# Two graph layers on eight cores: the first tile of x comes in two halves of its columns

## Chip, cores and metric

The kernel runs on the 8 cores of one Trainium2 chip. The metric is the device time in microseconds of the slowest core. Nothing is exchanged between the cores: each computes all of the first layer and its own 64 of the 512 output columns of the second (the host rolls the columns so that a core's own ones come first).

## What is computed

`x` is 2048 x 512, `adj` is 2048 x 2048, the weight 512 x 512. Cut to what matters:

```python
h = relu(layernorm(x))
x = x + (adj @ (h @ weight) + bias)
h = relu(layernorm(x))
s = (adj + adj.T) * 0.5
s = s + eye(N); deg = sum(s, axis=1); dinv = where(deg > 0, deg ** -0.5, 0)
x = x + (adj @ (dinv[:, None] * s * dinv[None, :])) @ h
```

## The kernel before

**Tiles.** x lies in SBUF as 16 tiles of 128 rows x 512 columns (`xb`). The transpose of adj is read in 4 blocks of 512 columns (index b), each in 8 groups (index g) of 256 rows, that is two tiles of 128 rows side by side: 128 partitions x 1024 numbers, 512 KB. Step s = 8b + g multiplies group g of block b with two tiles of h. TensorE works on products of float32 split into a high and a low part: three matmuls (lines 373 to 375) for each product, with `h_hi`, `h_lo`, `a_hi`, `a_lo`.

**Step 0 is different.** It starts before anything can be split: it takes h's tiles 0 and 1 whole (`h_plain`) and adj_t's group 0 unsplit (`a_raw`), with one float32 matmul for each product, which the profile shows as two records (line 388). Eight products make the step: for k = 0 and 1 (tile of h and half of the group) the four column pieces c = 0 to 3 of 128. Ahead of c = 0 TensorE waits for half k of the group (`first_in[k]`) and for `plain_ready`. Before step 0 TensorE runs 32 warm-up matmuls on the identity (line 438).

**Loads.** All loads go out on SP's queue in the order in which they are written: x's tile 0 (line 254), tile 1, the first half of adj_t's group 0 (line 258), tile 2, tile 3, the second half, group 1 (line 231), and then pairs of x's tiles (line 270) and groups in turn. Group 3 takes the buffer of group 0, so its load waits on SP until step 0 is done, and so does all that is queued behind it.

**Layer norm of the first tiles.** VectorE runs bn_stats on 512 columns (line 657) and bn_aggr (line 663), then writes the negated mean (line 669). ScalarE takes the root of variance + eps (line 570) and centres with relu (line 535, x to `h_raw`). VectorE takes the reciprocal (line 679) and refines it (lines 684 and 690) to `rstd` (line 692). For tiles 0 and 1 ScalarE then scales `h_raw` by `rstd` into `h_plain` (line 578); for tiles 2 and up it writes `h_hi` (line 541) and VectorE `h_lo` (line 697). `h_raw` and `h_plain` lie in the buffer `sum_raw`, and the trace shows them by that name.

**Order.** Each engine runs its instructions in the order in which they are written, and a wait on a semaphore holds all that is behind it. On ScalarE the order is: root 0, centre 0, scale 0, root 1, centre 1, scale 1, root of tiles 2 and 3, centre 2, split of group 1 (line 529), h_hi of tile 2, and so on. On VectorE the refinement of tile 0 is interleaved with bn_stats of tile 1; then come the refinement of tile 1, bn_stats of tiles 2 and 3, their refinement, the low part of group 1 (line 653) and h_lo of tile 2, with which step 1 can begin. Much later ScalarE copies `h_plain` into `h_hi` for tiles 0 and 1, behind a wait on `plain_ready` (lines 600 to 602).

Of the kernel before, what the change touches and what calls it, by code (L numbers as in the profile page):

```python
# [7 lines left out]
ALU = mybir.AluOpType  # L8
ACT = mybir.ActivationFunctionType

CORES = 8
P = 128
N, D = 2048, 512
# [43 lines left out]
def build_program():  # L57
    nc = bass.Bass("TRN2", target_bir_lowering=False)
# [8 lines left out]
    x_tiles = x.rearrange("(t p) d -> t p d", p=P)  # L67
# [5 lines left out]
    def sb(name, shape, dt=FP32):  # L73
        nonlocal at
        v = nc.alloc_sbuf_tensor_at(name, shape, dt, offset=at).ap()
        at += -(-4 * int(np.prod(shape[1:])) // 32) * 32
        return v
# [15 lines left out]
    xb = sb("xb", [P, NT, D])  # L93
# [5 lines left out]
    stats = sb("stats", [P, 2, 6])  # L99
    mv = sb("mv", [P, NT, 2])  # L100
# [5 lines left out]
    rstd = sb("rstd", [P, NT])  # L106
    neg_mean = sb("neg_mean", [P, NT])
# [9 lines left out]
    h_raw = sum_raw[:, 4:6, :].rearrange("p h (t d) -> p (h t) d", d=D)  # L117
    h_plain = sum_raw[:, 8, :].rearrange("p (t d) -> p t d", d=D)
# [8 lines left out]
    with nc.psum_tensor("acc", [P, 8, 512], FP32) as acc, nc.Block() as block:  # L127
# [6 lines left out]
        def bank(b, c):  # L134
            return RING[(BT * b + c) % len(RING)]

        sem = nc.alloc_semaphore
        first_in = [sem(f"first_in{k}") for k in range(GK)]
        x_in = [sem(f"x_in{i}") for i in range(len(HEAD))]
        x3_in = sem("x3_in")  # L140
        w_in, bias_in = [sem(f"w_in{c}") for c in range(ND)], sem("bias_in")
        raw_in = [sem(f"raw_in{i}") for i in range(RAWS)]
# [7 lines left out]
        chain = sem("vector_chain")  # L150
        table_fed = sem("table_fed")
        var_ready, mean_ready, root_ready, rstd_ready = \
            sem("var_ready"), sem("mean_ready"), sem("root_ready"), sem("rstd_ready")
        plain_ready = sem("plain_ready")
# [28 lines left out]
        def split_count(t):  # L183

            return t - 1 if t >= 2 else NT - 1 + t
# [38 lines left out]
        def _(sp):  # L224
# [28 lines left out]
            def load_x_tile(t, landed):  # L253
                sp.dma_start(xb[:, t, :], x_tiles[t, :, :]).then_inc(landed, 16)  # L254
# [2 lines left out]
                cols = slice(k * BW, (k + 1) * BW)  # L257
                sp.dma_start(a_raw[:, 0, cols], adj_t[0, 0, :, cols]).then_inc(first_in[k], 16)

            load_x_tile(0, x_in[0])  # L260
            load_x_tile(1, x_in[1])
            load_first(0)
            load_x_tile(2, x_in[2])
# [38 lines left out]
            for b in (1, 2):  # L302
                n, t = NG * b, BT * b
# [67 lines left out]
        def _(pe):  # L371
            def three(dst, wh, wl, mh, ml, first, last):
                nc.tensor.matmul(dst, wh, mh, start=first, stop=False)  # L373
                nc.tensor.matmul(dst, wh, ml, start=False, stop=False)  # L374
                return nc.tensor.matmul(dst, wl, mh, start=False, stop=last)  # L375

            def layer1(b, g):
                s = NG * b + g
                if s > 0:
                    pe.wait_ge(a_lo_ready, s)  # L380

                def part(c, k):
                    t, m, n = GK * g + k, slice(c * P, (c + 1) * P), slice(k * BW, (k + 1) * BW)
                    if s == 0:
                        if c == 0:
                            pe.wait_ge(first_in[k], 16)
                            pe.wait_ge(plain_ready, k + 1)
                        return nc.tensor.matmul(acc[:, bank(b, c), :], h_plain[:, k, m], a_raw[:, 0, n],  # L388
                                                start=t == 0, stop=False)
                    if c == 0 and (b == 0 or g == 0):  # L390
                        pe.wait_ge(h_lo_ready, split_count(t))
                    if t == 0 and BT * b + c >= len(RING):
                        pe.wait_ge(x1_ready, BT * b + c - len(RING) + 1)
                    return three(acc[:, bank(b, c), :], h_hi[:, t, m], h_lo[:, t, m], a_hi[:, s % 2, n], a_lo[:, s % 2, n],
                                 t == 0, t == NT - 1)

                if g < NG - 1:
                    for k in range(GK):
                        for c in range(ND):
                            ins = part(c, k)  # L400
                    ins.then_inc(step_used, 1)
                else:
                    for c in range(ND):
                        for k in range(GK):
                            ins = part(c, k)
                        ins.then_inc(t_done, 1)
# [116 lines left out]
        def _(act):  # L523
# [7 lines left out]
            def center(i, t):  # L531
                act.wait_ge(mean_ready, i + 1)
                if t >= 6:
                    act.wait_ge(h_lo_ready, split_count(t - 4))
                nc.scalar.activation(h_raw[:, t % 4, :], xb[:, t, :], ACT.Relu, bias=neg_mean[:, t:t + 1])\
                  .then_inc(centered, 1)
# [30 lines left out]
            def root_head(i):  # L567
                c0, c1 = HEAD[i]
                act.wait_ge(var_ready, i + 1)
                nc.scalar.activation(rt[:, 1, c0:c1], mv[:, c0:c1, 1], ACT.Sqrt, bias=eps[:, :])\  # L570
                  .then_inc(root_ready, 1)

            for t in range(2):
                root_head(t)
                center(t, t)
                act.wait_ge(centered, t + 1)
                act.wait_ge(rstd_ready, t + 1)
                nc.scalar.activation(h_plain[:, t, :], h_raw[:, t, :], ACT.Copy, scale=rstd[:, t:t + 1])\
                  .then_inc(plain_ready, 1)
            root_head(2)  # L580
            center(2, 2)
            split_a(1)
# [4 lines left out]
            for i in range(3, len(HEAD)):  # L587
                c0, c1 = HEAD[i]
# [9 lines left out]
                if i >= len(HEAD) - ND:  # L598
                    split_w(i - len(HEAD) + ND)
            for t in range(2):  # L600
                act.wait_ge(plain_ready, t + 1)
                nc.scalar.copy(h_hi[:, t, :], h_plain[:, t, :]).then_inc(h_hi_ready, 1)

            for b in range(1, NB):
# [35 lines left out]
        def _(dve):  # L640
            steps = [0]

            def noted(ins):
                steps[0] += 1
                ins.then_inc(chain, 1)
                return steps[0]
# [9 lines left out]
            def bn_stats(t):  # L656
                return noted(nc.vector.bn_stats(stats[:, t % 2, :], xb[:, t, :]))  # L657

            def end_stats(i, bn):
                c0, c1 = HEAD[i]  # L660
                dve.wait_ge(chain, bn)
                for t in range(c0, c1):
                    ins = nc.vector.bn_aggr(mv[:, t, :], stats[:, t % 2, :])  # L663
                    if t == c1 - 1:
                        ins.then_inc(var_ready, 1)
                    else:
                        noted(ins)
                dve.wait_ge(var_ready, i + 1)
                nc.vector.tensor_scalar(neg_mean[:, c0:c1], mv[:, c0:c1, 0], -1.0, None, ALU.mult)\
                  .then_inc(mean_ready, 1)  # L670
# [66 lines left out]

            noted(nc.vector.memset(eps[:, :], EPS))
            nc.vector.memset(gscale[:, 0:1], 1.0).then_inc(table_fed, 1)
            dve.wait_ge(x_in[0], 16)  # L740
            end_stats(0, bn_stats(0))
            end_stats(1, end_rstd(0, HEAD[1]))
            end_rstd(1)
            dve.wait_ge(x_in[2], 16)
# [99 lines left out]
            for b in range(1, NB):  # L844
                n, t = NG * b, BT * b
# [68 lines left out]
            for m in range(2):  # L914
                scale = half_dinv.rearrange("p (h i) -> p i h", h=2)[:, BT * m:BT * (m + 1), :]
# [30 lines left out]
```

## Time and profile before

| | us |
|---|---|
| median of 3 runs | 294.37 |
| lowest, highest | 294.06, 295.74 |
| the profiled execution | 294.42 |
| its span on the slowest core (core 2) | 292.8 |
| spans of the 8 cores | 291.9 to 292.8 |
| TensorE busy | 286.8 (98%) |
| VectorE busy | 164.5 (56%) |
| ScalarE busy | 74.1 (25%) |

A profile is one execution, and times in it are from the first instruction of a core. The chain that ended last is followed back from the last instruction to what released each step. Idle time in front of an instruction is put down to the semaphore that came last. A matmul is pipelined, so its own duration is longer than the distance between two matmuls. Idle time of an engine that is not the bottleneck costs nothing.

### The profile page before, as it was taken

What the parts mean: (1) busy time and instruction counts of PE and PEld (TensorE: products, weight loads), DVE (VectorE), ACT (ScalarE), POOL (GpSimd) and SP (SyncE); (2) the same over time, 40 slices, a digit from 0 to 9 for tenths busy, and PEclk for the clock granted to TensorE, in tenths of its full rate; (3) what the DMA queues carried; (4) which work ended last, traced back from release to release, by engine and by line L of the source; (5) the groups of instructions that cost most, each with busy time, mean ns of one, the idle gap of its engine ahead of it and who ended that gap; (6) DMA issues with size and microseconds to landing.
All of it is one profiled execution on the core that took longest, in us unless ns stands there. A gap on an engine that the chain in (4) does not pass through costs nothing.

```text
span 292.8 us, 4345 instructions; the slowest of 8 cores (291.9 to 292.8 us)
## 1 busy us (share of the span) xinstructions
PE 286.8 (98%) x1400; PEld 208.4 (71%) x1400; DVE 164.5 (56%) x358; ACT 74.1 (25%) x112; POOL 15.8 (5%) x18
## 2 busy tenths in 40 slices
PE   7899999999999999999999999999999999999995
PEld 7478788888875867888678588888588887343453
DVE  3598999999681455688303827786416756310100
ACT  3667886501121122102202123011112120100101
POOL 0000000000006000000006000000024000000000
PEclk9999999999999999999999999999999999999999
DMA  5959999999965997781279899519999999990001
GB/s 119 346 156 297 347 247 344 333 297 326 323 197 149 291 348 207 267 260 50 96 197 290 285 258 288 166 49 291 322 320 326 330 329 322 337 316 30 20 18 38
DMA packets 23158, 69.76 MB, mean 238 GB/s; under 512 B 2272, under 2 KB 5472, under 8 KB 23136
## 3 DMA queue, kind: packets, MB, share of 16 engines
q1 hardware_dynamic: 23136, 69.48, 75.9%
q8 instruction: 12, 0.20, 0.3%
q14 instruction: 10, 0.08, 0.2%
HBM read 68.94 MB, written 0.52 MB: 237 GB/s over the span
## 4 chain that ended last, share of the span: by engine, by line
PE 90%; DMA 5%; DVE 2%; issue 1%; SPq 0%; ACT 0%; DVEq 0%; ACTq 0%
PE acc L373 23%; PE acc L374 22%; PE acc L375 22%; PE acc L429 10%; PE acc L485 9%; PE acc L388 2%; DMA a_raw<-adj_t 2%; DMA xb<-x 2%; PE acc L460 1%; DVE h_lo L697 1%; DVE a_lo L653 0%; SPq L254 0%; DVE stats L657 0%; ACT h_hi L541 0%; DVE mv L663 0%
## 5 line engine op out<-in xcount | busy, mean ns | idle before, releaser
L373 PE MATMUL acc<-a_hi,h_hi 128*128 128x512 f32 x248 | 97.6, 394 | 0.2 <-DVE h_lo L697 0.2
L374 PE MATMUL acc<-a_lo,h_hi 128*128 128x512 f32 x248 | 96.7, 390 | 0.0
L375 PE MATMUL acc<-a_hi,h_lo 128*128 128x512 f32 x248 | 96.6, 390 | 0.0
L373 PEld LDWEIGHTS acc<-a_hi,h_hi 128*128 128x128 f32 x248 | 46.6, 188 | 14.5 <-issue 5.2
L653 DVE TENSOR_TENSOR a_lo<-a_raw,a_hi 128x1024 fp32r<-128x1024 f32 x27 | 33.9, 1255 | 36.2 <-ACT a_hi L529 36.2
L375 PEld LDWEIGHTS acc<-a_hi,h_lo 128*128 128x128 f32 x248 | 46.6, 188 | 9.7
L374 PEld LDWEIGHTS acc<-a_lo,h_hi 128*128 128x128 f32 x248 | 46.6, 188 | 9.5
L529 ACT CAST a_hi<-a_raw 128x1024 fp32r<-128x1024 f32 x27 | 28.1, 1046 | 80.2 <-PE acc L375 80.0
L729 DVE SCALAR_TENSOR_TENSOR sum_raw<-sum_raw,tr_raw 128x1024 f32<-128x1024 f32 x27 | 32.5, 1222 | 6.3 <-DMA tr_raw<-adj_t_rows 5.0
L429 PE MATMUL acc<-sum_raw,xb 128*64 128x512 f32 x108 | 27.4, 598 | 0.0
L367 POOL TENSOR_TENSOR xb<-xb,bias_sb 128x512 f32<-128x512 f32 x12 | 15.1, 1288 | 206.2 <-DVE a_lo L653 206.2
L373 PE MATMUL acc<-w_hi,t_hi 128*128 128x512 f32 x64 | 24.9, 390 | 0.0
L374 PE MATMUL acc<-w_lo,t_hi 128*128 128x512 f32 x64 | 24.9, 389 | 0.0
L375 PE MATMUL acc<-w_hi,t_lo 128*128 128x512 f32 x64 | 24.9, 389 | 0.0
L485 PE MATMUL acc<-late,xb 128*64 128x512 f32 (+1 forms) x124 | 23.9, 524 | 0.0
L429 PEld LDWEIGHTS acc<-sum_raw,xb 128*64 128x64 f32 x108 | 8.0, 136 | 15.8 <-issue 15.8
L485 PEld LDWEIGHTS acc<-late,xb 128*64 128x64 f32 x124 | 8.6, 137 | 11.8 <-issue 10.8
L925 DVE TENSOR_TENSOR late<-acc,xb 128x256 f32<-128x256 f32 (+1 forms) x5 | 1.9, 371 | 26.3 <-PE acc L460 26.3
L788 DVE TENSOR_TENSOR t_lo<-acc,t_hi 128x512 fp32r<-128x512 f32 x16 | 11.0, 690 | 8.7 <-ACT t_hi L552 8.5
L375 PEld LDWEIGHTS acc<-w_hi,t_lo 128*128 128x128 f32 x64 | 12.0, 188 | 2.5
L374 PEld LDWEIGHTS acc<-w_lo,t_hi 128*128 128x128 f32 x64 | 12.0, 188 | 2.5
L373 PEld LDWEIGHTS acc<-w_hi,t_hi 128*128 128x128 f32 x64 | 12.0, 188 | 2.5
(76 smaller groups left out, 195.9 us busy)
## 6 DMA issues: line engine op xcount, KB each, us to landing
tr_raw<-adj_t_rows SPq DMA_DIRECT2D x31, 512.0 KB, 9.1
a_raw<-adj_t SPq DMA_DIRECT2D x27, 512.0 KB, 7.5
sum_raw<-adj SPq DMA_DIRECT2D x27, 512.0 KB, 10.2
late<-adj_t SPq DMA_DIRECT2D x26, 512.0 KB, 13.0
xb<-x SPq DMA_DIRECT2D x6, 512.0 KB, 9.4
xb<-adj SPq DMA_DIRECT2D x5, 512.0 KB, 9.0
tr_raw<-adj_t SPq DMA_DIRECT2D x3, 512.0 KB, 9.0
xb<-x SPq DMA_DIRECT2D x4, 256.0 KB, 5.0
```

Of the source, the lines that this page charges most:

```text
L367: nc.gpsimd.tensor_tensor(xb[:, t, :], xb[:, t, :], bias_sb[:, :], ALU.add)\
L373: nc.tensor.matmul(dst, wh, mh, start=first, stop=False)
L374: nc.tensor.matmul(dst, wh, ml, start=False, stop=False)
L375: return nc.tensor.matmul(dst, wl, mh, start=False, stop=last)
L388: return nc.tensor.matmul(acc[:, bank(b, c), :], h_plain[:, k, m], a_raw[:, 0, n], start=t == 0, stop=False)
L429: ins = nc.tensor.matmul(dst, g_own[:, t, :], mov, start=t == 0, stop=t == NT - 1)
L460: ins = nc.tensor.matmul(acc[half:half + OWN, to, i * n:(i + 1) * n], of[:, i, half:half + OWN], by, start=True, stop=True)
L485: ins = nc.tensor.matmul(acc[OWN * k:OWN * (k + 1), to, cols], z_own[:, GK * g + k, :], view[:, k * BW + cols.start:k * BW + cols.stop], s ...
L529: nc.scalar.copy(a_hi[:, s % 2, :], view).then_inc(a_hi_ready, 1)
L653: nc.vector.tensor_tensor(a_lo[:, s % 2, :], raw_slot(s)[0], a_hi[:, s % 2, :].bitcast(FP32), ALU.subtract).then_inc(a_lo_ready, 1)
L729: nc.vector.scalar_tensor_tensor(both, both, 1.0, sum_half(t, h, view), ALU.mult, ALU.add, accum_out=rowsum[:, t, h:h + 1])\
L788: nc.vector.tensor_tensor(t_lo[:, c, :], acc[:, bank(b, c), :], t_hi[:, c, :].bitcast(FP32), ALU.subtract)\
```

## The change

x's tile 0 is loaded by two transfers of 256 columns each (128 rows of 1 KB), with a semaphore for each, `x0_in`. VectorE runs one bn_stats per half as it lands and one bn_aggr over both. ScalarE scales tile 0 in two instructions, columns 0 to 127 and columns 128 to 511, and each raises `plain_ready`. TensorE waits for a count of 1 ahead of the first product, for 2 ahead of the second, and for 3 where tile 1 begins. `D` is 512 and `P` is 128.

```diff
-            load_x_tile(0, x_in[0])
+            for h in range(2):
+                cols = slice(h * D // 2, (h + 1) * D // 2)
+                sp.dma_start(xb[:, 0, cols], x_tiles[0, :, cols]).then_inc(x0_in[h], 16)
             load_x_tile(1, x_in[1])
             load_first(0)
...
                         if c == 0:
                             pe.wait_ge(first_in[k], 16)
-                            pe.wait_ge(plain_ready, k + 1)
+                            pe.wait_ge(plain_ready, 1 + 2 * k)
+                        if c == 1 and k == 0:
+                            pe.wait_ge(plain_ready, 2)
...
-                nc.scalar.activation(h_plain[:, t, :], h_raw[:, t, :], ACT.Copy, scale=rstd[:, t:t + 1])\
-                  .then_inc(plain_ready, 1)
+
+                for c0, c1 in ((0, P), (P, D)) if t == 0 else ((0, D),):
+                    nc.scalar.activation(h_plain[:, t, c0:c1], h_raw[:, t, c0:c1], ACT.Copy, scale=rstd[:, t:t + 1])\
+                      .then_inc(plain_ready, 1)
...
             for t in range(2):
-                act.wait_ge(plain_ready, t + 1)
+                act.wait_ge(plain_ready, t + 2)
...
-            dve.wait_ge(x_in[0], 16)
-            end_stats(0, bn_stats(0))
+
+            for h in range(2):
+                dve.wait_ge(x0_in[h], 16)
+                bn = noted(nc.vector.bn_stats(stats[:, h, :], xb[:, 0, h * D // 2:(h + 1) * D // 2]))
+            dve.wait_ge(chain, bn)
+            nc.vector.bn_aggr(mv[:, 0, :], stats[:, :, :]).then_inc(var_ready, 1)
+            dve.wait_ge(var_ready, 1)
+            nc.vector.tensor_scalar(neg_mean[:, 0:1], mv[:, 0:1, 0], -1.0, None, ALU.mult).then_inc(mean_ready, 1)
```

## Rows read from the trace of the kernel before

**Rows 1.** The page: busy time by engine; the chain that ended last, by line.

```profile
PE 286.8 (98%) x1400; PEld 208.4 (71%) x1400; DVE 164.5 (56%) x358; ACT 74.1 (25%) x112; POOL 15.8 (5%) x18
...
PE acc L373 23%; PE acc L374 22%; PE acc L375 22%; PE acc L429 10%; PE acc L485 9%; PE acc L388 2%; DMA a_raw<-adj_t 2%; DMA xb<-x 2%; PE acc L460 1%; DVE h_lo L697 1%; DVE a_lo L653 0%; SPq L254 0%; DVE stats L657 0%; ACT h_hi L541 0%; DVE mv L663 0%
```

**Rows 2.** The cores: span, mean granted TensorE clock.

```profile
core 0: 292.5 us, clock 1.000
...
core 2: 292.8 us, clock 1.000
...
core 7: 291.9 us, clock 0.998
```

**Rows 3.** TensorE's waits, core 2, whole span: us in total, times, longest.

```profile
PE acc L388 <- DMA a_raw<-adj_t: 0.9, 1, 0.9
...
PE acc L373 <- DVE h_lo L697: 0.2, 1, 0.2
```

**Rows 4.** Chain that ended last, core 2, in order of time: start us, us, what.

```profile
1.06 0.39 SPq L254
...
1.51 0.42 SPq L254
...
1.98 6.96 DMA a_raw<-adj_t
```

**Rows 5.** Timeline, core 2, start: start, us, engine, line, out<-in, [idle before <-releaser].

```profile
1.90 6.34 PE L438 MATMUL acc<-identity 128*64 128x64 f32 x64 [1.90 <-POOL identity L360]
...
3.95 0.69 DVE L657 BATCH_NORM_STATS2 stats<-xb 128x6 f32<-128x512 f32 x1 [2.72 <-DMA xb<-x]
...
6.89 0.72 ACT L578 ACTIVATE sum_raw<-sum_raw,rstd 128x512 f32<-128x512 f32 x1 [0.89 <-DVE rstd L692]
...
9.18 7.11 PE L388 MATMUL acc<-a_raw,sum_raw 128*128 128x512 f32 x16 [0.94 <-DMA a_raw<-adj_t]
```

**Rows 6.** Timeline, core 2: tile 3's statistics, h_lo of tile 2, step 1's fourth matmul.

```profile
10.63 0.70 DVE L657 BATCH_NORM_STATS2 stats<-xb 128x6 f32<-128x512 f32 x1 [0.40 <-DMA xb<-x]
...
14.95 0.75 DVE L697 SCALAR_TENSOR_TENSOR h_lo<-sum_raw,rstd,h_hi 128x512 fp32r<-128x512 f32 x1
...
16.82 0.39 PE L373 MATMUL acc<-a_hi,h_hi 128*128 128x512 f32 x1
```

**Rows 7.** Timeline, core 0: first product, step 1's fourth matmul.

```profile
8.57 7.11 PE L388 MATMUL acc<-a_raw,sum_raw 128*128 128x512 f32 x16 [0.68 <-DMA a_raw<-adj_t]
...
16.61 0.39 PE L373 MATMUL acc<-a_hi,h_hi 128*128 128x512 f32 x1
```

**Rows 8.** Timeline, core 7: first product, step 1's fourth matmul.

```profile
8.25 7.12 PE L388 MATMUL acc<-a_raw,sum_raw 128*128 128x512 f32 x16
...
15.94 0.40 PE L373 MATMUL acc<-a_hi,h_hi 128*128 128x512 f32 x1
```

**Rows 9.** DMA of core 2, 1 to 11 us, 40 slices of 0.25 us.

```profile
DMA  0000491999973996053334965976999999999999
GB/s 0 0 0 0 156 106 74 369 385 361 393 279 98 180 156 74 25 8 8 16 74 156 180 147 156 254 213 229 279 254 344 361 410 418 418 377 410 418 393 393
```

**Rows 10.** Groups by line and form, core 2: x count | busy, mean ns of one.

```profile
L635 ACT COPY xb<-acc 128x512 f32<-128x512 f32 x3 | 1.8, 585 | 20.7 <-PE acc L485 20.7
L827 DVE TENSOR_TENSOR xb<-xb,mv 128x256 f32<-128x256 f32 x3 | 1.3, 420 | 0.0
L635 ACT COPY xb<-acc 128x256 f32<-128x256 f32 x2 | 0.7, 372 | 6.6 <-PE acc L485 6.6
L827 DVE TENSOR_TENSOR xb<-xb,mv 128x128 f32<-128x128 f32 x2 | 0.6, 286 | 0.0
```

**Rows 11.** The page: DMA issues, count, KB each, median us to landing.

```profile
xb<-x SPq DMA_DIRECT2D x6, 512.0 KB, 9.4
xb<-adj SPq DMA_DIRECT2D x5, 512.0 KB, 9.0
```

More of the change, by code:

```diff
@@ L139, in build_program @@
         x_in = [sem(f"x_in{i}") for i in range(len(HEAD))]
+        x0_in = [sem(f"x0_in{h}") for h in range(2)]
         x3_in = sem("x3_in")
```

## Prediction

> **What bounds the kernel now.** I read the page first: TensorE is busy for 98% of the span, and the chain that ended last is almost all matmul lines [rows 1]. So what counts is when TensorE starts its steady work and whether it is held after that. The list of TensorE's waits on the slowest core gives the holds: 0.9 us ahead of the first product (line 388) until adj_t's piece lands, and 0.2 us once at line 373 for h_lo [rows 3]. Next I set the cores side by side. From the fourth matmul of step 1 (the second one of line 373) to the end of the core's span, core 2 needs 292.8 - 16.82 = 275.98 us, core 0 needs 292.5 - 16.61 = 275.89 us, core 7 needs 291.9 - 15.94 = 275.96 us [rows 2, 6 to 8]. These cores reach that matmul at times 0.88 us apart, and their ends are 0.9 us apart. So a shift of the start passes to the end one for one, later or earlier, and nothing behind it swallows it: the loads of the later groups wait for step 0 and move with it.
>
> Two chains set the start of step 1. One is the first product itself: from its start to that fourth matmul it is 7.64 us on core 2 and 7.69 us on core 7 [rows 5 to 8]. The other is x's tiles 2 and 3: on core 2, tile 3 lands at 10.63 (its statistics start there, after a wait for the DMA), and h_lo is written from 14.95 on, 0.75 us long, which is 15.70 [rows 6]. On core 0 the same stretch is 16.61 - 8.57 = 8.04 us, so there the x chain holds step 1 back by some 0.4 us; on cores 2 and 7 the product does, with the other chain close behind.
>
> What starts the first product on core 2? Three things must be there. The warm-up matmuls run to 1.90 + 6.34 = 8.24 us. h_plain's tile 0 is written by 6.89 + 0.72 = 7.61 us [rows 5]. adj_t's first piece was issued at 1.98 and lands 6.96 us later, at 8.94 [rows 4], and the product starts at 9.18. The order of the three is the point: h_plain is the earliest, with 8.94 - 7.61 = 1.33 us to spare against the piece and 0.63 us against the warm-up. On core 7 there is no wait for a DMA, and the product starts at 8.25, where the warm-up ends [rows 8]. So the step that this change makes shorter ends last on none of these cores.
>
> **The change part by part.** *The statistics in halves.* One bn_stats of 512 columns takes 0.69 us [rows 5]. VectorE's slope is (420 - 286) / 128 = 1.05 ns a column [rows 10], so a half is about 0.69 - 0.27 = 0.42 us. The first half runs while the second lands; behind the last landing there is 0.42 us instead of 0.69, 0.27 us less, out of which comes what the second half lands later (below). The two together are 0.84 us, 0.15 more work, but VectorE sat idle there for 2.72 us. I take 0.2 us gained for variance, mean, rstd of tile 0. The Trainium skill (VectorE: DVE Perf Modes, the section on the fixed extra latency of SBUF-source ops) speaks against such cuts: each instruction pays a fixed cost, and it wants tiles of 512 elements or more. By the rows that fixed part is 0.15 us here and lies in idle time, so by the page and by the rows the sum is the same unless the engine were short of time.
>
> *ScalarE's scale in 128 and 384 columns.* One instruction of 512 columns takes 0.72 us [rows 5]. ScalarE's slope is (585 - 372) / 256 = 0.83 ns a column [rows 10]. So 128 columns take 0.72 - 0.32 = 0.40 us and 384 columns 0.72 - 0.11 = 0.61 us: the first product's weights are there 0.32 us sooner, and the whole tile costs 0.29 us more, somewhat less if the two overlap. The first piece is then ready at 7.61 - 0.2 - 0.32 = about 7.1 us, the whole at about 7.6 to 7.7. The second product (columns 128 to 255) asks for it at the earliest one product after 8.24, so the added wait of TensorE holds nobody. Behind ScalarE's pieces is queued the root of tile 1, so its chain moves by -0.2 + 0.29 = +0.1 us at most; tile 1 is asked for after four products, several microseconds on. Cost zero; if that cover were gone it would be 0.1 us.
>
> *The queue of SP.* There is one more issue. It starts 0.46 us behind the one ahead (1.51 to 1.98 [rows 4]). Everything behind it on SP's queue is issued 0.46 us later: tile 1, adj_t's first piece, tiles 2 and 3, the second piece, group 1 and so on. Does that reach the landings? The first issue is at 1.06 and the first bytes move in the slice from 2.0 to 2.25, about 1 us later. In the slices up to 4.0 us the engines move (156 + 106 + 74 + 369 + 385 + 361 + 393 + 279) x 0.25 = 531 KB [rows 9], which is tiles 0 and 1 (2 x 262 KB). So adj_t's piece gets its turn at about 4.0, though issued at 1.98 and able to start at about 3.0. With the change it is issued at 2.44 and could start at 3.4, still before its turn: 0.6 us in hand. Tile 1 is in by about 4.0 by the same count, and its statistics queue behind those of tile 0, which end after that. Then come slices with 8 to 180 GB/s from 4.0 to 6.5 us, in which several transfers are already queued and hardly anything moves; whatever makes them slow, it is no lack of issues. I count 0 for the issue itself; the other bound is all of it, +0.46 us.
>
> *Rows of 1 KB.* Each half moves 128 rows of 1 KB in place of 2 KB. The nearest row is that of adj into xb, also 1 KB at a time: 9.0 us for 512 KB, against 9.4 us for x's pairs in 2 KB [rows 11]. So from below it is nothing. From above it is a small charge for each of 128 more rows, and I take +0.1 us for everything that lands behind it: tile 1, adj_t's piece, tile 3. The Trainium skill (DMA: Bandwidth & Descriptors, Rules for kernel authors and Bandwidth) says the opposite of the edit: small transfers should be put together. Estimated from its table for that page's way of issuing (0.95 us for 64 KB, 6.15 us for 1 MB), two transfers of 128 KB would be some 0.6 us longer than one of 256 KB, and by it the sum would be 295.0.
>
> **The sum.** The first product starts when adj_t's piece lands or the warm-up ends, and neither is made earlier; the piece lands 0.1 us later. Tile 3's chain also ends 0.1 us later. The 0.5 us gained for h_plain goes into its 1.33 us of slack. The profiled execution is 294.42 us (span 292.8, and 1.6 around it), the median 294.37; with +0.1 both give 294.5. The change takes nothing off the chain that sets the end, so I forecast no difference that can be measured.
>
> **The rivals.** *A: the weights were what counted.* If TensorE's start followed h_plain after all, it would come 0.5 us sooner, and core 2 would end at 293.9. For it: the earlier piece is real. Against it: the wait is put down to adj_t's DMA on core 2 (0.9 us) and core 0, and to nothing on core 7 [rows 3, 7, 8]. To show, it would need the warm-up and the piece of adj_t both to be over by 7.6. Chance 0.06. *B: the added issue passes through.* The chain of waits on core 2 does start with SP's issues and then the DMA [rows 4]. If the time from issue to landing, 6.96 us, is a fixed one and not a turn in a queue, then adj_t's piece, tile 3 and group 1 land 0.46 us later and the kernel takes 294.9. It decides from the point at which the piece could not start before its turn at 4.0, that is if an issue needs over 1.56 us (2.44 to 4.0) until its bytes move, where x's first one needed about 1. Chance 0.20. The Trainium skill's page on DMA, by the rule named above, would choose this case. *C: a second slow stretch.* There is a slow stretch at x's first packets (106 and 74 GB/s between 2.25 and 2.75) and the long one from 4.0 to 6.5 us [rows 9]. If the later issue and the smaller rows let it begin anew, or one core's adj_t piece is caught longer by it, that core pays up to its length: at 1.5 to 2.5 us this is 296.0 to 297.0, slower than before. The point from which it decides: one core is enough, since the time is that of the slowest, but a core like core 7 has 0.9 us in hand against core 2 and must lose that first. For it: the landing of the piece already differs by up to 0.9 us between cores. Against it: the bytes and their order stay as they are. Chance 0.05. *The change as forecast*, 0.66. The rest, 0.03, is a chance shift downwards: all cores land as core 7 does, 293.5.
>
> **How the numbers follow.** The likeliest is 294.5. The runs shown lie from 294.06 to 295.74, a spread that comes with the slowest core's first landing. The range for 8 in 10 runs from 293.8 (rival A at 293.9) to 295.2 (rival B at 294.9 and some of that spread). What a measurement of this kernel can tell from no change is about 0.5%, that is 1.5 us. Rivals A and B stay within it; only C leaves it upwards. Faster by over 0.5% would need 292.9, more than even a start at core 7's time gives: 0.02. Slower 0.05, within 0.93.
>
> **What would show it.** In the profile of the changed kernel: two bn_stats of about 0.42 us; h_plain's first piece written by about 7.1 us; the first product still starting at adj_t's landing or at the warm-up's end, 8.2 to 9.3 us; line 373's second matmul 7.6 to 8.1 us behind it; and 276 us from there to the end. adj_t's landing against its issue tells the forecast from rival B: 6.96 us shrinks to about 6.6 if it is a turn in a queue, and stays if it isn't. I am wrong if the product starts before 8.2 us, if the first landing of adj_t is more than 0.5 us later on most cores, or if the 276 us change.

## The result, and the profile after

The changed kernel takes 296.16 us (median of 22 runs), the kernel before, run beside it, 294.83 us. The ratio is 1.0045 with a 95% interval from 1.0028 to 1.0061: slower by 1.3 us, clear of noise, and outside the range that was given. The ratio leaves out runs over 1.5% above the fastest of their kernel, among them three of the changed kernel (299.8 to 300.1 us) in which one or two cores at a mean clock of 0.992 to 0.994 end 3 to 6 us late, as cores 4 and 5 do in the profile below, so that they may well belong to the change. The profiled execution, 298.87 us with a span of 297.2 on core 5, lies near the upper end of the kernel's runs (294.55 to 300.12), so its start and its later part are read apart.

The cores of the changed kernel (span, mean granted clock), against [rows 2]:

```profile
core 0: 292.9 us, clock 1.000
core 1: 292.9 us, clock 1.000
core 2: 293.3 us, clock 1.000
core 3: 292.0 us, clock 1.000
core 4: 297.0 us, clock 0.994
core 5: 297.2 us, clock 0.994
core 6: 293.4 us, clock 1.000
core 7: 292.7 us, clock 1.000
```

The timeline of core 2 after the change, up to step 1's fourth matmul, against [rows 5, 6]:

```profile
1.07 0.86 SPq L263 DMA_DIRECT2D xb<-x  x2
...
1.99 0.42 SPq L255 DMA_DIRECT2D xb<-x  x1
2.45 0.43 SPq L259 DMA_DIRECT2D a_raw<-adj_t  x1
...
3.73 0.43 DVE L750 BATCH_NORM_STATS2 stats<-xb 128x6 f32<-128x256 f32 x1 [2.49 <-DMA xb<-x]
...
4.40 0.43 DVE L750 BATCH_NORM_STATS2 stats<-xb 128x6 f32<-128x256 f32 x1 [0.24 <-DMA xb<-x]
...
5.62 0.16 DVE L686 RECIPROCAL rt<-rt 128x1 f32<-128x1 f32 x1 [0.23 <-ACT rt L575]
...
7.22 0.69 DVE L664 BATCH_NORM_STATS2 stats<-xb 128x6 f32<-128x512 f32 x1 [1.43 <-DMA xb<-x]
7.83 0.14 DVE L691 SCALAR_TENSOR_TENSOR rt<-rt 128x1 f32<-128x1 f32 x1
...
8.34 0.16 DVE L699 SCALAR_TENSOR_TENSOR rstd<-rt 128x1 f32<-128x1 f32 x1
...
8.60 0.91 ACT L585 ACTIVATE sum_raw<-sum_raw,rstd 128x128 f32<-128x128 f32 x2 [2.39 <-DVE rstd L699]
...
9.23 7.11 PE L393 MATMUL acc<-a_raw,sum_raw 128*128 128x512 f32 x16 [0.91 <-ACT sum_raw L585]
...
10.69 1.29 DVE L664 BATCH_NORM_STATS2 stats<-xb 128x6 f32<-128x512 f32 x2
...
15.73 0.75 DVE L704 SCALAR_TENSOR_TENSOR h_lo<-sum_raw,rstd,h_hi 128x512 fp32r<-128x512 f32 x1
...
16.62 0.47 PE L376 MATMUL acc<-a_hi,h_hi 128*128 128x512 f32 x1 [0.29 <-DVE h_lo L704]
...
17.40 0.40 PE L376 MATMUL acc<-a_hi,h_hi 128*128 128x512 f32 x1
```

Tile 0's halves land in time, and the reciprocal for its rstd is done at 5.78. The next instruction on VectorE is not the next step of that rstd but bn_stats of tile 1 (line 664), and it waits 1.43 us for tile 1's transfer. All that VectorE has behind it moves with it: the rest of tile 0's rstd (8.34), the rstd of tile 1, the statistics of tiles 2 and 3 (from 10.69; tile 3's waited for a transfer before [rows 6], now neither does), and h_lo of tile 2 (15.73 in place of 14.95). Step 1 waits for that h_lo, and its fourth matmul comes at 17.40 in place of 16.82.

The first product itself hardly moves on this core, 9.23 in place of 9.18. ScalarE's scale starts at 8.60 in place of 6.89, and the 0.91 us are put down to it, but adj_t's first piece lands at the same time: it is issued at 2.45 and lands 6.5 us later, at about 8.95, as before. On the eight cores the first product starts at 8.82 us on average, before at 8.58.

Tile 1's statistics started at 5.30 to 5.67 us on the eight cores of the kernel before and waited for no transfer; now they start at 5.67 to 7.22 and wait for tile 1 on all eight. From issue to landing tile 1 needs 3.6 to 5.1 us, mean 4.26, in place of 2.8 to 3.5, mean 3.06. So it lands at 6.2 us on average in place of 4.6, of which the later issue is 0.5 us. adj_t's piece, issued 0.47 us later, lands at 8.4 in place of 8.3 (mean from issue to landing 5.96 in place of 6.35).

The DMA engines of core 2 after, 1 to 11 us in slices of 0.25 us, against [rows 9]:

```profile
DMA  0000027999350405998955949679999699999989
GB/s 0 0 0 0 0 78 274 307 311 168 16 16 0 8 8 197 369 311 139 172 57 90 205 131 270 131 205 320 287 197 262 205 328 393 426 410 475 360 344 352
```

Before, 531 KB had moved when the slow stretch began at about 4.0 us: tiles 0 and 1. Now (78 + 274 + 307 + 311 + 168) x 0.25 = 285 KB have moved when it begins, between 3.25 and 3.5 us: tile 0 and little more. Most of tile 1 has fallen into it.

From the fourth matmul of step 1 to the end there was 275.84 to 275.98 us on every core before. After the change core 2, whose fourth matmul stands at 17.40, has 293.3 - 17.40 = 275.9. Over the eight cores that matmul comes at 16.08 to 17.40 us, mean 16.73, in place of 15.94 to 16.82, mean 16.30. So 0.4 us of the loss are the start's on average, and 0.6 us on core 2. Core 0 loses another 0.25 us behind it, cores 1, 6 and 7 another 0.4 to 0.8, and cores 4 and 5 about 4 us. For core 5 the chain of waits shows a late pair of x's tiles, loaded behind group 3, and the clock by stretches what came of it (columns: span of time, its length, busy time and count of each engine, granted clock, DMA share, GB/s). First the chain (start, us, what), then one row of TensorE's timeline, then the stretches:

```profile
21.82 14.90 DMA xb<-x
...
40.10 0.76 DVE h_lo L704
...
40.99 0.48 PE acc L376
41.47 0.43 PE acc L377
...
45.10 0.23 PE acc L377
```

```profile
40.99 0.48 PE L376 MATMUL acc<-a_hi,h_hi 128*128 128x512 f32 x1 [2.14 <-DVE h_lo L704]
```

```profile
38.00:40.00 2.00, 0.85 (x4) 0.38 (x2) 1.79 (x7) 1.82 (x4) 0.00 (x0) 1.00 1.04 350
40.00:42.00 2.00, 1.01 (x3) 0.90 (x4) 2.00 (x4) 2.00 (x5) 0.00 (x0) 0.83 0.98 298
42.00:44.00 2.00, 2.00 (x6) 1.51 (x6) 1.85 (x9) 0.99 (x2) 0.00 (x0) 0.50 1.02 340
44.00:46.00 2.00, 2.00 (x9) 1.58 (x8) 1.94 (x4) 2.00 (x5) 0.00 (x0) 0.82 0.95 330
46.00:48.00 2.00, 2.00 (x11) 1.63 (x10) 1.86 (x7) 1.13 (x2) 0.00 (x0) 1.00 1.04 307
```

TensorE stands for 2.14 us; then the granted clock is 0.5 (1.2 of 2.4 GHz) for some 3.4 us (by the shares 0.83, 0.50 and 0.82 of the three stretches), and matmuls come 0.43 us apart instead of 0.23. The ten from 40.99 to 45.10 take 4.11 us in place of 2.3, which is 1.8 us more, so this one late transfer costs 3.9 us, and that is what core 5 needs more (297.2 - 17.34 = 279.86 against 275.97). The Trainium skill (TensorE: Matmul & The Clock Gate, What's actually happening) says that a monitor sets the clock by how busy the array has been recently; the rows agree, in that 0.5 follows the hold.

### The profile page after: what moved, and what is told of

Same layout as the page of the kernel before. It is cut to its first block, busy times and chain, and to the rows that moved or that the text cites. A ratio compares the mean times of both kernels' runs of the same rounds, so it can differ in the third digit from the quotient of the medians.

```text
span 297.2 us, 4350 instructions; the slowest of 8 cores (292.0 to 297.2 us)
## 1 busy us (share of the span) xinstructions
PE 288.6 (97%) x1400; PEld 209.4 (70%) x1400; DVE 164.7 (55%) x359; ACT 74.4 (25%) x113; POOL 15.8 (5%) x18
## 4 chain that ended last, share of the span: by engine, by line
PE 85%; DMA 8%; DVE 3%; SPq 1%; issue 1%; ACT 1%; DVEq 0%; ACTq 0%
PE acc L376 22%; PE acc L377 22%; PE acc L378 22%; PE acc L434 10%; PE acc L490 9%; DMA xb<-x 5%; DMA a_raw<-adj_t 3%; PE acc L465 1%; DVE h_lo L704 1%; DVE a_lo L660 1%; DVE stats L664 0%; SPq L255 0%; ACT a_hi L534 0%; SPq L259 0%; SPq L263 0%
## 5 line engine op out<-in xcount | busy, mean ns | idle before, releaser
L557 ACT CAST t_hi<-acc 128x512 fp32r<-128x512 f32 x16 | 9.4, 586 | 17.9 <-PE acc L378 17.9
```

What stands on the lines that cost most here:

```text
L557: nc.scalar.copy(t_hi[:, c, :], acc[:, bank(b, c), :]).then_inc(t_hi_ready, 1)
```

## The experiments

Two theories stood first. *L, the loads*: one more transfer ahead pushes tile 1 into the slow stretch, and VectorE's order makes h_plain wait for it. *C, the compute*: more instructions on ScalarE and VectorE cost the time. Each ratio below is against the kernel before on the same chip, with its 95% interval.

**e1: only the second transfer.**

```diff
-            load_x_tile(0, x_in[0])
+            for h in range(2):
+                cols = slice(h * D // 2, (h + 1) * D // 2)
+                sp.dma_start(xb[:, 0, cols], x_tiles[0, :, cols]).then_inc(x_in[0], 16)
...
-            dve.wait_ge(x_in[0], 16)
+            dve.wait_ge(x_in[0], 32)
```

> Only the transfer of the change: x's tile 0 comes in two transfers of 256 columns, and VectorE waits for both, then runs one bn_stats of 512 columns as before; ScalarE scales all at once. Theory L (the loads): the second transfer makes tile 1 fall into the slow stretch of the DMA engines, VectorE's bn_stats of tile 1 stands inside the refinement of tile 0, so h_plain is late. Then this kernel has the whole loss: tile 1's statistics start at 5.5 to 7.3 us in place of 5.3 to 5.7, and the time is 0.3 to 0.6% over the kernel before. Theory C (the compute instructions, more of them on ScalarE and VectorE, cost the time): ratio 1.000, tile 1's statistics as before.

Ratio 1.0052 (1.0028 to 1.0076). Tile 1's statistics start at 5.84 to 7.24 us; on cores 1, 2, 4 and 6 they wait for tile 1's transfer, on the others they are late because tile 0 came late. From issue to landing tile 1 needs 4.06 us on average. The timeline of its core 2 shows tile 1 holding VectorE as in the changed kernel, without any of its compute. Here h_plain is late enough to hold the first product too, since its first piece isn't written ahead of the rest:

```profile
6.80 0.69 DVE L659 BATCH_NORM_STATS2 stats<-xb 128x6 f32<-128x512 f32 x1 [0.54 <-DMA xb<-x]
...
8.18 0.72 ACT L580 ACTIVATE sum_raw<-sum_raw,rstd 128x512 f32<-128x512 f32 x1 [1.48 <-DVE rstd L694]
...
9.04 7.10 PE L390 MATMUL acc<-a_raw,sum_raw 128*128 128x512 f32 x16 [0.73 <-ACT sum_raw L580]
```

**e3: only the compute.** Tile 0 in one transfer, the rest as in the change:

```diff
+            load_x_tile(0, x_in[0])
-            for h in range(2):
-                cols = slice(h * D // 2, (h + 1) * D // 2)
-                sp.dma_start(xb[:, 0, cols], x_tiles[0, :, cols]).then_inc(x0_in[h], 16)
```

> Only the compute of the change: x's tile 0 comes in one transfer; two bn_stats of 256 columns one behind the other, and ScalarE's scale in 128 and 384 columns. Theory L: tile 1 lands as before, h_plain's first piece is ready some 0.2 us earlier (-0.32 for ScalarE's smaller piece, +0.15 for the statistics), nothing waits for it, ratio 1.000 (0.999 to 1.001). Theory C: 1.003 to 1.006.

Ratio 0.9991 (0.9976 to 1.0005). On its core 2 the first product starts where the warm-up ends, although ScalarE has been done since 7.7:

```profile
3.77 0.75 DVE L747 BATCH_NORM_STATS2 stats<-xb 128x6 f32<-128x256 f32 x2 [2.53 <-DMA xb<-x]
5.42 0.69 DVE L661 BATCH_NORM_STATS2 stats<-xb 128x6 f32<-128x512 f32 x1
6.80 0.91 ACT L582 ACTIVATE sum_raw<-sum_raw,rstd 128x128 f32<-128x128 f32 x2 [0.88 <-DVE rstd L696]
...
8.26 7.13 PE L390 MATMUL acc<-a_raw,sum_raw 128*128 128x512 f32 x16
```

e1 and e3 settle it between L and C as to the cost: the second transfer holds the whole loss, and the compute costs and brings nothing that can be measured. How the second transfer costs it is asked in what follows.

**e2: halves by rows.** 64 rows of 2 KB in each transfer, so that rows and issues come apart:

```diff
-            load_x_tile(0, x_in[0])
+            for h in range(2):
+                rows = slice(h * P // 2, (h + 1) * P // 2)
+                sp.dma_start(xb[rows, 0, :], x_tiles[0, rows, :]).then_inc(x_in[0], 16)
```

> x's tile 0 in two transfers again, but of 64 rows of 2 KB each, so one more issue on SP's queue and no more rows than before; compute as before. What starts the slow stretch is in question. Theory N (number of rows): it starts behind some 256 rows, which here are tile 0 and tile 1 as before; then tile 1's statistics start as before (5.3 to 5.7 us), adj_t's first piece is slow, and the ratio is 1.000. Theory T (third transfer): it starts with the third transfer in the queue, which is tile 1; then tile 1's statistics start at 5.5 to 7.3 us and the ratio is that of two column halves, 1.003 to 1.006.

Ratio 1.004 (1.0024 to 1.0057); tile 1's statistics start at 6.32 to 7.72 us. It isn't the number of rows, nor their size. (The first of these two issues takes longer, so tile 1 is issued at 2.33 us here, in e1 at 1.98.)

**e4: the changed kernel with tile 1's bn_stats behind tile 0's rstd.**

```diff
-            end_stats(1, end_rstd(0, HEAD[1]))
+            end_rstd(0)
+            dve.wait_ge(x_in[1], 16)
+            end_stats(1, bn_stats(1))
```

> The changed kernel, with VectorE's wait for tile 1 and its bn_stats moved out of the refinement of tile 0's rstd to behind it. Theory L with VectorE's order as the link: h_plain's tile 0 is then ready by about 7.0 to 7.5 us on every core though tile 1 lands late, the first product waits for adj_t's piece or the warm-up alone, and no core shows a wait of TensorE for ScalarE's scale. What remains of the loss is what the later landings of tiles 2 and up cost: ratio 1.001 to 1.004 if both count, 1.000 if the order was all. If the order was no link, the ratio stays at 1.0045.

Ratio 1.0037 (1.0012 to 1.0062), which isn't told apart from 1.0045 by its interval. Its profile is of the fastest of its twelve runs (294.7 us), so it shows the links and not the price. h_plain's scale starts at 6.03 to 6.83 us, on no core does TensorE wait for ScalarE's scale, and the first product starts at 7.94 to 9.05 us, on average 8.33 against 8.82 in the changed kernel and 8.58 before. Yet step 1's fourth matmul comes at 16.41 on average, before at 16.30: on cores 1, 2 and 3 it waits for h_lo, behind statistics of tiles 2 and 3 that waited 0.2 to 0.8 us for their transfers, and on cores 0 and 5 ScalarE's split of group 1 waits for adj_t, on core 0 so:

```profile
12.89 1.04 ACT L534 CAST a_hi<-a_raw 128x1024 fp32r<-128x1024 f32 x1 [1.58 <-DMA a_raw<-adj_t]
```

So h_plain's lateness accounts for the smaller part of the loss: the average core still loses 0.42 us with it gone, where it loses 0.57 in e1 (table below). The move takes tile 0's rstd out from behind tile 1's wait, but leaves the rstd of tile 1 and the statistics of tiles 2 and 3 behind it.

**e6: the same move in the kernel before,** as a control (the last diff, on the kernel before).

> The control for it: the kernel before with VectorE's bn_stats of tile 1 moved behind the refinement of tile 0, loads as before. h_plain's tile 0 gets ready some 0.5 us earlier, into slack, and tile 1's some 0.5 us later, into slack too; both theories expect a ratio of 1.000 (0.999 to 1.001).

Ratio 1.0006 (0.9985 to 1.0028).

**e7: a transfer that nobody uses, between tiles 0 and 1.**

```diff
+            sp.dma_start(spare[0:16, :], x_tiles[0, 0:16, 0:4]).then_inc(spare_in, 16)
```

> The kernel before with one more transfer between tile 0 and tile 1, of 16 rows of 16 bytes, that nobody uses (a wait for it stands at the very end). It adds an issue on SP's queue and almost no bytes or rows. Theory T or theory I (what costs is one more issue ahead, not bytes or rows): tile 1 falls into the slow stretch, its statistics start at 5.5 to 7.3 us on most cores, ratio 1.003 to 1.006. Theory R (rows or bytes of the transfers ahead count): tile 1 lands as in the kernel before, its statistics start at 5.3 to 5.7 us, ratio 1.000 to 1.001.

Ratio 1.0022 (1.0005 to 1.0039). Tile 1's statistics start at 5.62 to 7.12 us, over 5.9 on five cores of eight, and it needs 3.79 us from issue to landing. The ratio lies below the 1.003 to 1.006 of theories T and I and above the 1.001 of R. By it 256 bytes and an issue cost about half of what a half tile costs; by the average core they cost all of it (below).

**e8: the changed kernel with the second half issued by ScalarE.**

```diff
+            act.dma_start(xb[:, 0, D // 2:D], x_tiles[0, :, D // 2:D]).then_inc(x0_in[1], 16)
             act.wait_ge(table_fed, 1)
```

> The changed kernel with the second half of tile 0 issued from ScalarE's own queue at its start, so that SP's queue has no more issues than before and adj_t's piece is its third again. If the place in SP's queue is what counts, tile 1 (now second there) lands as in the kernel before and the loss is gone: ratio 0.998 to 1.001. If it is the rows or the number of transfers on all queues together, tile 1 lands at 5.5 us or later and the ratio stays at 1.003 to 1.005.

Ratio 1.0006 (0.9994 to 1.0018). The bytes, the rows, the number of transfers and all of the compute are those of the changed kernel; only SP's queue is one issue shorter (and the half comes by a second queue at the same time), and the loss is gone. Tile 1 needs 3.42 us from issue to landing. Its statistics start at 5.31 to 6.11 us and wait for no transfer, and nothing waits for ScalarE. Core 2 of this kernel:

```profile
6.11 0.69 DVE L663 BATCH_NORM_STATS2 stats<-xb 128x6 f32<-128x512 f32 x1
7.49 0.91 ACT L584 ACTIVATE sum_raw<-sum_raw,rstd 128x128 f32<-128x128 f32 x2 [0.88 <-DVE rstd L698]
...
8.39 7.11 PE L391 MATMUL acc<-a_raw,sum_raw 128*128 128x512 f32 x16
```

**e12: the cause taken further.** Tile 0 in four transfers of 128 columns on SP's queue, compute as before (e1 with `range(4)` and pieces of `P`).

> The cause taken twice and more: tile 0 in four transfers of 128 columns (512 bytes a row), compute as before. Tile 1 is fifth in the queue and issued at about 2.9 us instead of 1.51. Theory of the place in the queue: every transfer ahead costs, tile 1's statistics start at 6.5 us or later on most cores, the first product at 8.5 to 10.5 us, ratio 1.006 to 1.012, more than with two transfers (1.0052). If the loss comes only from tile 1 being third or later, and is full by then, the ratio stays at 1.004 to 1.006.

Ratio 1.010 (1.0084 to 1.0116), twice that of e1 for three added issues in place of one. Part of it is clock: on cores 1 and 4 TensorE stood 2.17 and 2.46 us ahead of the first product, and step 1's fourth matmul then comes 9.33 and 9.15 us behind it in place of 7.64. The first product starts at 9.10 to 10.45 us, on six cores behind adj_t's piece. This is core 0, where both transfers are late:

```profile
7.11 0.69 DVE L659 BATCH_NORM_STATS2 stats<-xb 128x6 f32<-128x512 f32 x1 [0.57 <-DMA xb<-x]
8.49 0.72 ACT L580 ACTIVATE sum_raw<-sum_raw,rstd 128x512 f32<-128x512 f32 x1 [1.53 <-DVE rstd L694]
...
9.88 7.11 PE L390 MATMUL acc<-a_raw,sum_raw 128*128 128x512 f32 x16 [2.10 <-DMA a_raw<-adj_t]
```

**e5, e10, e11: other orders, which might have been faster.** e5 puts adj_t's first piece ahead of tile 1, with tile 1's bn_stats moved as in e4. e10 issues tile 1 from ScalarE's queue, and e11 does so with adj_t's first piece.

```diff
# e5
             load_x_tile(0, x_in[0])
+            load_first(0)
             load_x_tile(1, x_in[1])
-            load_first(0)
# e10
-            load_x_tile(1, x_in[1])
...
+            act.dma_start(xb[:, 1, :], x_tiles[1, :, :]).then_inc(x_in[1], 16)
# e11
-            load_first(0)
...
+            act.dma_start(a_raw[:, 0, 0:BW], adj_t[0, 0, :, 0:BW]).then_inc(first_in[0], 16)
```

> The kernel before with the order of the first loads turned: tile 0, then adj_t's first piece, then tile 1; and VectorE's bn_stats of tile 1 moved behind the refinement of tile 0, so that tile 1's landing can't hold h_plain. Theory T (the third transfer in the queue is the first slow one, whatever it reads): adj_t's piece is now second and lands by 4.5 to 5 us, tile 1 is third and lands at 5.5 to 7 us; the first product starts when the warm-up ends, 7.2 to 8.5 us, and the slowest core gains some 0.5 us, unless tile 3's chain holds step 1 anyway: ratio 0.997 to 1.000. Theory A (adj_t's addresses are slow at first reading): adj_t's piece is still slow and lands at 7 us or later, and tile 1 behind it too; ratio 1.000 to 1.005.

> The kernel before with tile 1 issued from ScalarE's queue at its start, so that every transfer behind tile 0 on SP's queue is issued 0.46 us earlier and adj_t's first piece is second there. If an earlier place is worth what a later one costs, adj_t's piece lands up to 0.5 us earlier, the first product starts when the warm-up ends on more cores, and tile 3 lands earlier: ratio 0.997 to 0.999. If the engines' slow stretch takes whatever comes next, it is 1.000; if tile 1 suffers beside tile 0, 1.001 to 1.004.

> The kernel before with adj_t's first piece issued from ScalarE's queue at its start, beside tile 0 on SP's. If adj_t's piece then lands before 5.5 us, the first product starts at the end of the warm-up on all cores, and what is left is tile 3's chain: 0.997 to 1.000. If its reads are slow whenever they come, they hold up tile 1 behind them, h_plain is late and the ratio is 1.002 to 1.006.

Ratios 1.003 (1.0015 to 1.0044), 1.0119 (1.01 to 1.0138) and 1.0153 (1.0123 to 1.0184). None is faster, and e10 and e11 lie above every range that was expected. In e5 the first product does start earlier, at 7.36 to 8.58 us, but tile 1's statistics start at 6.93 to 9.07, and step 1 pays. In e10 tile 0 itself is late on four cores (its statistics start at 6.44 to 6.69 us, at 4.32 to 4.52 on the others): two queues share the engines, and the one transfer that all depends on waits with the rest. In e11 tile 0's statistics start at 5.87 to 7.13 us on all cores; its core 3:

```profile
PE acc L387 <- ACT sum_raw L578: 3.8, 1, 3.8
```

**e9, e13, e14, e15: what starts the slow stretch?** e9 and e15 hold SP between tile 0's and tile 1's issue, with no transfer added. e13 (the changed kernel) and e14 (the kernel before) move adj_t's first piece behind tile 3.

```diff
# e9
             load_x_tile(0, x_in[0])
+            sp.wait_ge(identity_made, 2)
# e15
+            sp.wait_ge(table_warm, 1)
# e13, e14
             load_x_tile(1, x_in[1])
-            load_first(0)
             load_x_tile(2, x_in[2])
             load_x_tile(3, x3_in)
+            load_first(0)
```

> The kernel before; SP waits for GpSimd's identity (made at about 1.75 us) between tile 0's issue and tile 1's. Tile 1 is then issued at about 1.85 us instead of 1.51, and is still second in the queue; no transfer and no row is added. Theory M (the moment: what is issued later than some 1.8 us comes into the slow stretch): tile 1's statistics start at over 5.8 us on half of the cores or more, ratio 1.002 to 1.005. Theory T (the number of transfers ahead of it in the queue): tile 1 lands as in the kernel before, its statistics start at 5.3 to 5.7 us, ratio 1.000 to 1.001.

> The changed kernel with adj_t's first piece moved behind tile 3 in SP's queue (tile 0 in halves, tile 1, tile 2, tile 3, adj_t). Theory A (the slow stretch comes with the first reads of adj_t): the first four or five transfers of x are all quick, tile 1's statistics start at 5.0 to 5.5 us and tile 3 lands by 6 to 7 us; only adj_t is slow. Theory T (the third transfer and what follows is slow, whatever it reads): tile 1 lands at 5.5 to 7 us as in the changed kernel. The first product waits for adj_t in either case, so the time is over that of the changed kernel, 1.005 to 1.015.

> The kernel before with adj_t's first piece moved behind tile 3. Theory A: tiles 0 to 3 all land by some 6 us (1 MB at the 350 GB/s or more of x's first slices), and the slow stretch begins only behind them. Theory T: tile 2, now third, lands at 6 us or later and tile 3 behind it at 7 us or later. Ratio 1.003 to 1.012 by both, for the first product waits for adj_t.

> The kernel before with SP held between tile 0's issue and tile 1's until ScalarE's first activation is done, at about 2.8 us; tile 1 stays second in the queue and adj_t third. Theory M (the moment of issue): tile 1, issued 0.9 us later than in the changed kernel, is slow as there or slower and lands at 6 us or later. Theory T (the place): it needs what tile 0 needs from issue to landing, 2.6 to 3 us, and lands at 5.4 to 5.8 us. Ratio 1.003 to 1.008 by both, as all that is behind is 1.3 us later.

e9: 1.0003 (0.9987 to 1.002), tile 1's statistics at 5.42 to 6.85 us, over 5.8 on six cores, but five of them only because tile 0 was late; core 5 alone waits for tile 1. e15: 1.0016 (0.9997 to 1.0036), though tile 1 is issued 0.8 us later than in the changed kernel; its statistics start at 5.78 to 7.52 us, and the ratio is below the 1.003 that both theories had as the least. e13: 1.0087 (1.0047 to 1.0127), tile 1's statistics at 5.59 to 6.96 us with no adj_t among the first five transfers. e14: 1.0076 (1.0039 to 1.0114); tile 2, now third, lands at 6.9 us on average, tile 3 at 8.3, which theory A had by about 6. e13 and e14 take their time because the first product waits until adj_t's late piece is there (it starts at 10.4 and 9.9 us on average), and on most cores a stretch of half clock follows that hold (step 1's fourth matmul comes 9.3 us behind the product in place of 7.64). The DMA engines of core 2 in e13, same slices:

```profile
DMA  0000037899099129449896999919899488989998
GB/s 0 0 0 0 12 98 262 311 357 98 0 123 172 8 90 262 90 115 262 270 205 197 360 295 295 246 74 229 238 246 229 172 311 320 434 352 475 393 385 328
```

The quick part ends at the same slice as in the changed kernel, at 3.25 us, with reads of x alone in the queue. So the first reads of adj_t don't start it. The moment of issue alone doesn't explain the loss either: held by 0.34 us (e9) tile 1 costs nothing that can be measured, where the second transfer of e1, with 0.47 us, costs 0.5%. The place behind one more transfer fits best. Second in the queue, tile 1 needs from issue to landing 3.06 us on average when issued at 1.51 (before), 3.42 at 1.84 (e9) and 3.26 even at 2.80 (e15); third, issued at 1.98, 4.26, 4.06 and 4.06 (the changed kernel, e1, e13), and 3.79 behind the 256 bytes of e7. Single cores don't follow it neatly (4.5 us on core 1 of e15, 2.6 on core 1 of e7), and what the engines do in that stretch stays open.

**The average core.** The time is that of the slowest core, and the slowest of eight scatters. The spans averaged over the eight cores of each run scatter less. Against the kernel before on the same chip, over the runs that enter the ratios, in us with two standard errors:

| kernel | average core | slowest core |
|---|---|---|
| e3, compute only | -0.06 (0.10) | -0.27 (0.31) |
| e6, bn_stats moved in the kernel before | +0.01 (0.15) | +0.18 (0.64) |
| e8, half on ScalarE's queue | +0.07 (0.09) | +0.10 (0.29) |
| e9, tile 1 held 0.34 us | +0.10 (0.13) | +0.11 (0.41) |
| e4, bn_stats moved in the changed kernel | +0.42 (0.22) | +1.23 (0.67) |
| e1, two loads | +0.57 (0.16) | +1.58 (0.65) |
| e7, 256 bytes | +0.68 (0.12) | +0.85 (0.33) |
| e15, tile 1 held 1.3 us | +0.71 (0.19) | +0.45 (0.51) |
| e2, halves by rows | +0.85 (0.15) | +1.17 (0.37) |
| e12, four loads | +1.99 (0.32) | +2.84 (0.52) |

The changed kernel's average core needs 292.99 us, where the kernel before has 292.30 to 292.41 in the four groups: +0.6 to 0.7. So an added issue costs the average core 0.6 to 0.7 us even if it moves 256 bytes, and a hold of all loads by 1.3 us costs no more than that. The remaining 0.6 to 0.7 us of the loss come from the slowest core, which ends further behind the average one. By an estimate between e9 and e15, a mere delay of 0.47 us would cost the average core 0.2 us; so most of what it loses goes with tile 1's place in the queue.

## Why the prediction was wrong, point by point

- *What bounds the kernel, and that a shift of the start passes to the end*: held for the start only. The 275.9 us behind step 1's fourth matmul stand on cores 2 and 3 after the change as on all before, but five cores need 0.4 us or more on top.
- *The statistics in halves*: 0.43 us each against 0.42 forecast [rows 5, 10]. Of the "0.2 us gained" 0.13 came about on average: the second half's statistics end at 4.50 us, the whole tile's had ended at 4.63. On core 2 they end later, 4.83 against 4.64, as the second half landed later by more than the 0.27 us that were saved.
- *ScalarE's pieces*: 0.40 and 0.60 us against 0.40 and 0.61, and 0.91 together. e3 shows that neither this nor the statistics moved the time.
- *The queue of SP, the step that failed*: "I count 0 for the issue itself", and with it "Tile 1 is in by about 4.0 by the same count, and its statistics queue behind those of tile 0". I gave the hand of 0.6 us to adj_t's piece and none to tile 1, the transfer right behind the added one. The 4.0 us came from a profile in which tile 1 was second in the queue; the start of the slow stretch was taken as fixed. It came 0.6 us earlier and took tile 1, which lands at 6.2 us on average in place of 4.6. And I asked what tile 1's statistics are queued behind, but not what is queued behind their wait on VectorE: the rstd of tiles 0 and 1, the statistics of tiles 2 and 3 and, at the end, the h_lo that step 1 waits for. On seven of eight cores step 1's fourth matmul now comes 0.9 us behind the end of that h_lo, which was so on four (0, 5, 6 and 7) before, and it comes 0.43 us later on average. In the sum this is the term "Tile 3's chain also ends 0.1 us later"; h_lo of tile 2 starts 0.48 us later (15.03 in place of 14.55 on average). h_plain lost its 1.33 us of slack as well, which by e4 was the smaller part.
- *Rows of 1 KB*: no part in it. Halves of 2 KB rows cost as much (e2).
- *adj_t's piece*: right on average. From issue to landing it was to shrink from 6.96 to about 6.6 on core 2 if it waits for its turn, and it is 6.5 there. On all cores it is 5.96 in place of 6.35, so 0.39 of the 0.47 us are absorbed. It landed over 0.5 us later on cores 0 and 5. Rival B, all 0.46 us added to it, is not what happened.
- *Rival A* fell: in e3 the first piece of the weights is ready 0.2 us earlier than before (7.4 against 7.6 us on average), the start follows adj_t's piece or the warm-up, and the ratio is 0.9991. Its condition, both of these over by 7.6, was met on none of its cores.
- *Rival C, a second slow stretch*, was the nearest: "the later issue and the smaller rows let it begin anew". It had the place wrong (adj_t instead of tile 1), and was given 0.05 and 1.5 to 2.5 us; measured are 1.3 us. The range ended at 295.2 because C was left outside it. That it came nearest is in part luck: the stretch took another transfer than it names, and about half of the loss lies in the later part.
- *The later part*: nothing in the prediction had a load behind group 3 come late. The holds of 2.1 and 2.3 us and the half clock on cores 5 and 4 belong to one execution. Such a late pair can also strike a core of a kernel whose loads are those of before (in e3, core 6 needs 277.2 us behind the fourth matmul). But it is more frequent with the change: a core at a mean clock of 0.995 or less stands in 6 of the 22 runs of the changed kernel and in 3 of 12 of e1, against 4 of 102 runs of the kernel before in the four groups (all under 301 us). Why a load further up the queue does this to later ones was not tried and stays open.

## What to carry to other kernels

An issue added at the head of a DMA queue is paid by the transfer right behind it, not only by the one whose wait stands in the critical chain: look up for each later transfer which instruction waits for it, and what is queued behind that instruction on its engine, even when the wait took no time before. To split a transfer for an earlier first piece is worth it only where that piece ends last; here the warm-up and adj_t's piece ended later. Judge a small change of the start by the average core beside the slowest. If it must be split, issue the second piece from another engine's queue, and try it, since other moves to that queue (e10, e11) made it worse.

## What the runs showed of the hardware that was not expected

- After the first bytes the DMA engines reach 262 to 393 GB/s for the first 0.3 to 0.5 MB and then much less for one to three microseconds: on core 2 before, 8 to 180 GB/s from 4.0 to 7.25 us; after, at most 16 from 3.5 to 4.75 us, then 57 to 370 in turns. The time at which this starts moved from 4.0 us to between 3.25 and 3.5 with one more transfer in SP's queue and the same bytes.
- A transfer of 256 bytes that nobody reads costs 0.22% at this place and the average core 0.68 us (e7); a half tile costs 0.4 to 0.5% and 0.57 to 0.85 us on SP's queue (e1, e2), and 0.06%, not told apart from nothing, on ScalarE's (e8).
- Two queues that start together don't share by need: tile 0, first on SP's queue, came 2 us later on half of the cores when tile 1 was issued beside it by ScalarE (e10).
- One hold of TensorE of 2.1 us was followed by a granted clock of 0.5 for some 3.4 us and so cost 3.9 us in all. The length of the hold alone doesn't decide it: ahead of the first product a hold of 1.93 us was followed by it (e2, core 1: 9.33 us to the fourth matmul of step 1 in place of 7.64), one of 2.90 us wasn't (e10, core 3: 7.63).
